# Four edits around the opening of a four-layer graph kernel: a TensorE warm-up, a new order of each block's matmuls, the input's normalise on ScalarE, row loads from step 36

**Profile.** The page is one execution under the profiler, slowest core; times in us unless marked ns, Lnnn a source line. Parts: engine busy times, 40 slices in busy tenths (PEclk is TensorE's granted clock), DMA queues, the critical chain, the costliest instruction groups (busy, mean ns, idle before and its releaser), DMA issues.

```text
span 1134.7 us, 12638 instructions
## 1 busy us (share of the span) xinstructions
PE 1109.1 (98%) x5120; PEld 921.1 (81%) x5120; DVE 732.6 (65%) x847; ACT 665.2 (59%) x638; POOL 0.7 (0%) x6
## 2 busy tenths in 40 slices
PE   4999999999999999999999999999999999999998
PEld 3777888888888888888888888888878888888886
DVE  7999775655665544777666475544547666549985
ACT  5775544443766575676676566666665344437663
POOL 0000000000000000000000000000000000000000
PEclk9999999999999999999999999999999999999999
DMA  9999565654998899878989887889986656548896
GB/s 373 367 369 351 215 226 199 224 219 152 357 392 309 305 333 330 329 265 308 337 315 334 293 331 290 313 319 322 330 296 239 244 193 215 202 170 326 323 358 216
DMA packets 56217, 328.70 MB, mean 290 GB/s; under 512 B 6240, under 2 KB 6240, under 8 KB 24928
## 3 DMA queue, kind: packets, MB, share of 16 engines
q1 hardware_dynamic: 55872, 327.18, 78.6%
q10 hardware_dynamic: 288, 0.72, 0.2%
HBM read 325.78 MB, written 2.10 MB: 289 GB/s over the span
## 4 chain that ended last, share of the span: by engine, by line
PE 84%; DVE 7%; DMA 5%; ACT 2%; issue 1%; SPq 0%; DVEq 0%; ACTq 0%
PE acc L705 26%; PE acc L709 26%; PE acc L706 26%; DVE a_low L537 5%; PE z L672 4%; DMA adj_row<-adj_rows 3%; DMA raw<-adj_blocks 2%; ACT a_high L472 1%; DVE u L594 1%; PE turned L663 1%; PE z L680 1%; ACT adj_row L479 0%; DVE g_low L606 0%; DVE stats L577 0%; ACT y L486 0%
## 5 line engine op out<-in xcount | busy, mean ns | idle before, releaser
L537 DVE TENSOR_TENSOR a_low<-raw,a_high 128x2048 fp32r<-128x2048 f32 x244 | 556.7, 2288 | 294.5 <-ACT a_high L472 294.3
L472 ACT ACTIVATE a_high<-raw 128x2048 fp32r<-128x2048 f32 x244 | 467.1, 1915 | 317.7 <-PE acc L709 273.2
L705 PE MATMUL acc<-a_high,g_high 128*128 128x512 f32 x1536 | 605.2, 394 | 17.6 <-DVE g_low L606 17.6
L709 PE MATMUL acc<-a_low,g_high 128*128 128x512 f32 x1536 | 599.3, 390 | 0.6 <-DVE a_low L537 0.6
L706 PE MATMUL acc<-a_high,g_low 128*128 128x512 f32 x1536 | 598.6, 390 | 0.0
L705 PEld LDWEIGHTS acc<-a_high,g_high 128*128 128x128 f32 x1536 | 289.0, 188 | 75.8 <-DVE g_low L606 18.6
L709 PEld LDWEIGHTS acc<-a_low,g_high 128*128 128x128 f32 x1536 | 288.7, 188 | 63.6 <-DVE a_low L537 3.2
L706 PEld LDWEIGHTS acc<-a_high,g_low 128*128 128x128 f32 x1536 | 289.1, 188 | 57.7
L479 ACT ACTIVATE adj_row<-adj_row 128x1024 f32<-128x1024 f32 x128 | 134.6, 1052 | 59.1 <-DMA adj_row<-adj_rows 58.2
L672 PEld LDWEIGHTS z<-w,y 128*128 128x128 f32 x384 | 49.8, 191 | 6.9 <-ACT y L486 3.2
L672 PE MATMUL z<-w,y 128*128 128x128 f32 x384 | 51.0, 276 | 1.5 <-ACT y L486 1.4
(11 more groups left out here) (30 smaller groups left out, 111.7 us busy)
## 6 DMA issues: line engine op xcount, KB each, us to landing
raw<-adj_blocks SPq DMA_DIRECT2D x244, 1024.0 KB, 6.5
adj_row<-adj_rows SPq DMA_DIRECT2D x128, 512.0 KB, 5.7
x<-x_t SPq DMA_DIRECT2D x8, 256.0 KB, 7.9
out_t<-x SPq DMA_DIRECT2D x8, 256.0 KB, 6.7
w<-weights ACTq DMA_DIRECT2D x1, 448.0 KB, 4.5
b<-biases ACTq DMA_DIRECT2D x1, 256.0 KB, 5.8
```

Source lines behind the costliest of these rows:

```text
L472: nc.scalar.activation(a_high[:, l % SPLIT_SLOTS, :], raw[:, l % RAW_SLOTS, :], ACT.Copy).then_inc(high_split, 1)
L537: nc.vector.tensor_tensor(a_low[:, l % SPLIT_SLOTS, :], raw[:, l % RAW_SLOTS, :], a_high[:, l % SPLIT_SLOTS, :].bitcast(F32), ALU.subtract ...
L705: nc.tensor.matmul(out, g_high[p % 2][:, g_at], high, start=first and k == 0, stop=False)
L709: step = nc.tensor.matmul(out, g_high[p % 2][:, g_at], low, start=False, stop=last and k == KT - 1)
```

**Old kernel.**

| | before |
|---|---|
| time, median of 3 runs | 1140.28 us (1139.57 to 1142.16) |
| profiled execution, own time | 1136.48 us |
| its span | 1134.7 us |
| TensorE (PE) busy | 1109.1 us, 98% |
| VectorE (DVE) busy | 732.6 us, 65% |
| ScalarE (ACT) busy | 665.2 us, 59% |
| moved by DMA | 328.70 MB, mean 290 GB/s |

**Computes.**

```python
# x: 4096 x 128, adj: 4096 x 4096, float32
h = relu(layernorm(x));  x = x + relu(adj @ (h @ kernel0) + bias0)          # one product with adj
h = relu(layernorm(x));  h = relu(adj @ (h @ W1) + b1)
x = x + relu(adj @ (h @ W2) + b2)                                          # two products
h = relu(layernorm(x));  T1 = adj @ h;  T2 = 2 * (adj @ T1) - h            # two products
x = x + h @ K0 + T1 @ K1 + T2 @ K2 + bias2
h = relu(layernorm(x));  x = x + (adj @ h) / rowsum(adj) @ W3              # one product
```

**Change tried.** Ahead of the first step TensorE transposes the identity 40 times into `turned`, which nothing reads. Within a step the eight matmuls with the high part of the block now come first, and the four with its low part after them. For the input (`START`) the normalise step moves to ScalarE, as one activation per 128 columns with scale and bias; VectorE makes the scale and the bias (`scale`). SyncE instead of ScalarE issues the loads of weights and biases, behind the load of block 12; the input's loads after the first get later due times. The row loads are due from step 36 on, one every 2.45 steps, where it was 92 and 2.0. The model of the scheduler has new figures, and so the order of all engines may differ.

```diff
 
-NORM = [("stats", "DVE", 1120, "residual"), ("aggregate", "DVE", 630, "stats"), ("deviation", "ACT", 290, "aggregate"),
-        ("normalize", "DVE", 1550, "deviation"), ("high", "ACT", 620, "normalize"), ("low", "DVE", 690, "high")]
+NORM = [("stats", "DVE", 880, "residual"), ("aggregate", "DVE", 400, "stats"), ("deviation", "ACT", 290, "aggregate"),
+        ("normalize", "DVE", 1300, "deviation"), ("high", "ACT", 620, "normalize"), ("low", "DVE", 690, "high")]
 FRONT = [("evacuate", "ANY", 690, None), ("post", "PE", 900, "evacuate")]
 KEEP = [("transpose", "PE", 440, "normalize"), ("keep", "ACT", 620, "transpose"), ("post_kept", "PE", 900, "keep"),
         ("add_kept", "DVE", 1380, "post_kept")]
 BIAS = [("bias", "DVE", 690, "post"), ("residual", "DVE", 690, "bias")]
 FOLLOW = {
-    START: [("stats", "DVE", 1120, None), *NORM[1:]],
+    START: [("stats", "DVE", 880, None), *NORM[1:3], ("scale", "DVE", 320, "deviation"),
+            ("normalize", "ACT", 1540, "scale"), *NORM[4:]],
     0: FRONT + BIAS + NORM,
     1: FRONT + [BIAS[0], ("high", "ACT", 620, "bias"), ("low", "DVE", 690, "high")],
     2: FRONT + BIAS + NORM + KEEP,
     3: [FRONT[0], ("transpose", "PE", 440, "evacuate"), ("high", "ACT", 620, "transpose"),
         ("low", "DVE", 690, "high"), ("post", "PE", 900, "transpose"), ("add", "DVE", 690, "post")],
-    4: FRONT + [("add", "DVE", 690, "post"), ("stats", "DVE", 1120, "add"), *NORM[1:]],
+    4: FRONT + [("add", "DVE", 690, "post"), ("stats", "DVE", 880, "add"), *NORM[1:]],
     5: FRONT + [("divide", "DVE", 1380, "post")],
...
-QUARTER, LOAD, HIGH, LOW, SAVE, DEGREE, DEGREE_LOAD, LATENCY = 681, 3050, 1920, 2290, 590, 1260, 1525, 150
+QUARTER, LOAD, HIGH, LOW, SAVE, DEGREE, DEGREE_LOAD, LATENCY = 681, 2900, 1920, 2290, 590, 1260, 1900, 150
 SHARED = {"z": {"post", "post_kept"}, "turned": {"transpose"}}
 RELEASE = {"z": {"bias", "add", "divide", "add_kept"}, "turned": {"keep", "low"}}
-DEGREE_FIRST, DEGREE_EVERY = 92, 2.0
+DEGREE_FIRST, DEGREE_EVERY = 36, 2.45
+WARM_UP = 40
...
     def step_due(i):
-        return 4 * QUARTER * i * 1.06
+        return 10000 + 4 * QUARTER * i * 1.05
 
...
                     before.add(("save" if kind == "n" else "evacuate", q, row))
-                before |= {("split_low", l, 0), ("low", p - 1, c)}
+                before |= {("split_high", l, 0), ("low", p - 1, c)}
+            if k == 2:
+                before.add(("split_low", l, 0))
             work(("tile", i, k), "PE", QUARTER, before, step_due(i) + k * QUARTER)
...
+        work(("split_low", l, 0), "DVE", LOW, {("split_high", l, 0)}, when - 1000)
+    work(("small", 0, 0), "DMA", 2000, {("load", 12, 0)}, 0)
+    work(("combine", 0, 0), "DVE", 510, {("small", 0, 0)}, 80000)
     for d in range(TILES * DEGREE_PARTS):
...
-            work(("x", r, 0), "DMA", 800, {("x", ENDED[n - 1][1], 0) if n else None}, 4000 * n - 20000)
+            work(("x", r, 0), "DMA", 800, {("x", ENDED[n - 1][1], 0) if n else None}, step_due(first_use[0, r]) - 24000 if n else 0)
         names = [f[0] for f in FOLLOW[p]]
         if p < 5 and (p + 1, r) in first_use:
-            goal = step_due(first_use[p + 1, r])
+            goal = step_due(first_use[p + 1, r]) - (8000 if p == START else 0)
         else:
...
     free = {"PE": 0.0, "ACT": 0.0, "DVE": 0.0, "DMA": 0.0}
...
                 continue
-            start = max(free[e], when + (0 if step in ("tile", "load", "x", "degree_load") else LATENCY))
+            if step in ("bias", "add_kept") and len(t_users) > 1 and t_users[-2] not in t_read:
+                continue
...
 
-            steps = dict(load=load, x=load_x, degree_load=load_rows)
+            def load_small(_, __):
+                sp.dma_start(w[:], weights).then_inc(small_loaded, 16)
+                sp.dma_start(b[:], biases).then_inc(small_loaded, 16)
+
+            steps = dict(load=load, x=load_x, small=load_small, degree_load=load_rows)
             for _, step, p, r in ORDER["DMA"]:
                 steps[step](p, r)
             for n, (p, r) in enumerate(ENDED[-BLOCKS:]):
...
         def _(act):
-            act.dma_start(w[:], weights).then_inc(small_loaded, 16)
-            act.dma_start(b[:], biases).then_inc(small_loaded, 16)
...
                                      bias=eps[:]).then_inc(std_ready, 1)
+
+            def normalize(p, r):
+                k = parity(p, r)
+                act.wait_ge(scaled, PLACE["DVE"]["scale", p, r])
+                for s in range(KT):
+                    step = nc.scalar.activation(subs(u[:, k, :])[:, s, :], subs(columns(x, r))[:, s, :], ACT.Relu,
+                                                bias=shift[:, k, s:s + 1], scale=rstd[:, k, s:s + 1])
+                step.then_inc(x_normalized, 1)
 
...
+                        act.wait_ge(x_normalized, PLACE["ACT"]["normalize", p, r])
+                    else:
+                        act.wait_ge(normalized, PLACE["DVE"]["normalize", p, r])
                     step = nc.scalar.activation(out, u[:, parity(p, r), :], ACT.Relu)
                 step.then_inc(g_high_ready, 1)
...
                 step.then_inc(moments_ready, 1)
 
+            def scale(p, r):
+                k = parity(p, r)
+                dve.wait_ge(std_ready, PLACE["ACT"]["deviation", p, r])
+                nc.vector.reciprocal(rstd[:, k, :], std[:, k, :]).then_inc(rstd_ready, 1)
+                dve.wait_ge(rstd_ready, PLACE["DVE"]["scale", p, r])
+                nc.vector.scalar_tensor_tensor(shift[:, k, :], moments[:, k, :, 0], -1.0, rstd[:, k, :],
+                                               ALU.mult, ALU.mult).then_inc(scaled, 1)
+
             def normalize(p, r):
...
                     dve.wait_ge(transposed, PLACE["PE"]["transpose", *last])
-                dve.wait_ge(rstd_ready, PLACE["DVE"]["normalize", p, r])
...
 
-            steps = dict(split_low=split_low, evacuate=evacuate, bias=bias, residual=residual, add=add,
-                         stats=stats_of, aggregate=aggregate, normalize=normalize, low=low,
+            steps = dict(split_low=split_low, combine=combine, evacuate=evacuate, bias=bias, residual=residual, add=add,
+                         stats=stats_of, aggregate=aggregate, scale=scale, normalize=normalize, low=low,
                          add_kept=add_kept, divide=divide)
-            for n, (_, step, p, r) in enumerate(ORDER["DVE"]):
-                if n == 24:
-                    combine_weights()
+            for _, step, p, r in ORDER["DVE"]:
...
 
+            pe.wait_ge(identity_made, 1)
+            for _ in range(WARM_UP):
+                nc.tensor.transpose(subs(turned[:])[:, 0, :], identity[:], identity[:])
+
...
                         _, step, q, row = follow.pop(0)
                         steps[step](q, row)
                     high = columns(a_high[:, l % SPLIT_SLOTS, :], k)
-                    low = columns(a_low[:, l % SPLIT_SLOTS, :], k)
                     g_at = slice((c * KT + k) * P, (c * KT + k + 1) * P)
                     if k == 0 and FIRST_STEP[l] == i:
                         pe.wait_ge(high_split, PLACE["ACT"]["split_high", l, 0])
                     nc.tensor.matmul(out, g_high[p % 2][:, g_at], high, start=first and k == 0, stop=False)
                     nc.tensor.matmul(out, g_low[p % 2][:, g_at], high, start=False, stop=False)
+                for k in range(KT):
+                    low = columns(a_low[:, l % SPLIT_SLOTS, :], k)
+                    g_at = slice((c * KT + k) * P, (c * KT + k + 1) * P)
                     if k == 0 and FIRST_STEP[l] == i:
                         pe.wait_ge(low_split, PLACE["DVE"]["split_low", l, 0])
                     step = nc.tensor.matmul(out, g_high[p % 2][:, g_at], low, start=False,
```

More of the change, by code:

```diff
@@ L167, in engine_orders @@
             ("tile", LAST_STEP[l - SPLIT_SLOTS], KT - 1) if l >= SPLIT_SLOTS else None}, when - 5000)
-        work(("split_low", l, 0), "DVE", LOW, {("split_high", l, 0)}, when - 2500)
+        work(("split_low", l, 0), "DVE", LOW, {("split_high", l, 0)}, when - 1000)
+    work(("small", 0, 0), "DMA", 2000, {("load", 12, 0)}, 0)
+    work(("combine", 0, 0), "DVE", 510, {("small", 0, 0)}, 80000)
     for d in range(TILES * DEGREE_PARTS):
@@ L226, in engine_orders @@
     held = {"z": None, "turned": None}
+    t_users, t_read = [], set()
     orders = {e: [] for e in free}
@@ L234, in engine_orders @@
                 continue
-            start = max(free[e], when + (0 if step in ("tile", "load", "x", "degree_load") else LATENCY))
+            if step in ("bias", "add_kept") and len(t_users) > 1 and t_users[-2] not in t_read:
+                continue
+            start = max(free[e], when + (0 if step in ("tile", "load", "x", "small", "degree_load") else LATENCY))
             rank = (start, -1 if e == "PE" and step != "tile" else due[key])
@@ L247, in engine_orders @@
                 held[what] = None
+        if step in ("bias", "add_kept"):
+            t_users.append(key)
```

(16 more changed lines are left out.)

**After the run.** Faster: a run takes 0.61% less time than it did.

| | before | after |
|---|---|---|
| time, median | 1142.16 us (1139.57 to 1146.10, 7 runs) | 1134.94 us (1133.10 to 1137.34, 7 runs) |
| ratio to before, 95% interval | | 0.9939 (0.9920 to 0.9958) |
| profiled execution, own time | 1136.48 us | 1133.10 us |
| its span | 1134.7 us | 1131.3 us |
| PE busy | 1109.1 us | 1117.6 us, of it 7.0 us transposes |

The kernel became faster by 0.6%, 7.2 us beside these runs and some 6 us beside the medians of the kernel before in the experiments (1140.8 to 1141.0). The two traces differ by only 3.4 us: both executions were short ones, that of the kernel before much more so, since all its runs in this study lie between 1135.3 and 1146.9 us. That gap became the main question.

What follows compares the result with a forecast made beforehand. TensorE was taken to bound the kernel, busy 1109.1 us, 98% of the span, with gains only where it idles or runs slowly. 4.5 + 1.7 + 1.5 = 7.7 us saved gave 1132.5 us, range 1127 to 1138.

Steps and rivals of the forecast that it cites:

- the three terms of the opening: Opening, until about 90 us: earlier TensorE start 4.5 us, warmed-up first matmuls 1.7, fewer waits as VectorE stays ahead 1.5.
- TensorE starts near 10.5 us, 4.5 us saved: Opening: first block's load behind fewer loads, high-part matmuls needing no `a_low`; TensorE starts near 10.5 us, saving 4.5 us.
- Warmed up, the first eight matmuls give back 1.7 us: First eight matmuls, 0.43 us apart against 0.225 later: 40 transposes in idle time warm TensorE up, giving back about 1.7 us.
- VectorE stays ahead, 1.5 us: Until about 90 us: eight normalises leave VectorE, about 6 us net; some of 2.6 us of waits goes, counted 1.5 us.
- The rival, that a fuller ScalarE would delay `a_high`: Opening: ScalarE, given about 12 us more over 80 us, delays `a_high`; TensorE waits 8 to 10 us anew: 1142 us.
- From 100 us on 0, give or take 2 us: After the opening: TensorE hardly waits, and earlier row loads only spread traffic; 0, give or take 2 us.

**Why the time came out as forecast, and by other terms than forecast.**

The forecast was 1132.5 us, 7.7 us less; measured were 1134.94 us, 7.2 us less than the kernel before run beside it and some 6 us less than its later medians. The sum held, but by luck: the opening, forecast at 7.7 us, gave 3.2 by its traces, and the rest came from the stretch after it, which was forecast at 0. Two of the three terms of the opening, 6.2 us together, show nowhere in the measured times.

*The main cause* is that TensorE waits less for work that ScalarE and VectorE do in a fixed order, at two places.

The first is the middle, steps 215 to 288, from about 640 to 860 us. Four traces of kernels with the old order took 215.8 to 220.3 us there (mean 218.2), six with the new scheduler's order 213.0 to 213.7 (mean 213.3), which is 4.8 us. Of these, 2.8 us lie in steps 215 to 219, where the copy of a finished block stood behind sums of rows that were still on their way, and TensorE waited for the copy. The other 2.0 us lie in steps 219 to 288. There TensorE waited 1.3 to 2.1 us for finished blocks in each of the four, in two of them behind the same kind of row sum, and in none of the six does a wait show.

The second is the opening. Step 31 began at 108.5 to 109.0 us in three traces of the kernel before, and at 104.1 to 106.3 in five traces of the changed one and of variants that kept the input's normalise on ScalarE (mean 105.6), which is 3.2 us. That the two are apart shows in a kernel with all of the change except the normalise on ScalarE: in its trace it had no lead at step 31 (110.4 us), and its median was still 4.4 us below the kernel before.

About 1.7 us is given back at the end (steps 355 to 383: 84.2 us, before 82.5), most of it around one wait of 1.0 us for VectorE near 1052 us, and some 0.4 us in the other stretches: 4.8 + 3.2 - 1.7 - 0.4 = 5.9 us, against 6 to 7 us between the medians. These sizes are read from a few traces; measured times confirm only parts of them, as told below.

*TensorE starts near 10.5 us, 4.5 us saved:* this term was mis-sized. It started at 12.35 us, and between 12.35 and 14.13 in five traces with the new load order. The step that failed: that matmuls with the high part need no `a_low`. They need `g_low`, and that still stands behind `a_low` in VectorE's order, so the first matmul follows the start of `a_high` by 4.9 us in every kernel. Nor do the microseconds of the start show in the time. With the old loads put back into the changed kernel it fell back to 15.01 us, and the time stayed at 1134.63. A load order like the new one put alone into the kernel before gave 1141.06 us beside 1140.87, but it brought the first matmul forward by only 0.7 us.

*Warmed up, the first eight matmuls give back 1.7 us:* this failed. The transposes end at 8.55 us, the engine idles 3.8 us, and the granted clock is at its lower level (1.2 of 2.4 GHz) from 13.4 us for about eight matmuls: only later than before. In the four other traces with transposes it had fallen before the first matmul. The first step takes 4.41 us with transposes, 4.14 without, 4.47 in the kernel before, and without them the kernel ran 1134.93 us. The Trainium skill's page "TensorE: Matmul & The Clock Gate" (Part 1, What's actually happening) says that the default state is throttled and that activity releases it. The trace agrees, since the first 23 transposes come 0.21 us apart and the last 16 0.11 us; and it adds that the clock can still fall when the engine is busy again after an idle stretch.

*VectorE stays ahead, 1.5 us:* the mechanism was right, and the size is open. With the normalise back on VectorE, that engine is full (19.93 of 20 us between 60 and 80 us), step 25 begins at 90.07 us instead of 85.92, and in that trace the lead of the opening is gone: step 31 begins 4.8 us later than the mean of the five. In time that kernel took 1136.61 us, 1.7 us more than the changed one, with intervals that overlap, and the traced execution was 2.0 us over its median. So the normalise is worth 1.7 us by the medians and up to 4.8 by the trace. The rival, that a fuller ScalarE would delay `a_high`, did not outweigh this: ScalarE rose to 18.36 of 20 us between 60 and 80 us, and the gain stayed. What it cost is open: the lead over the kernel before sank from 4.4 us at step 14 to 2.0 at step 22 before it came back, but with the normalise on VectorE it sank as much, from 1.0 to -2.1 us, so the dip is no sign of ScalarE.

*From 100 us on 0, give or take 2 us:* this was the large miss, and it came from reading one trace. In that execution PE waited 0.2 us for a copy to `y` near 646 us; in two more traces of the same kernel it waited 2.8 and 2.3 us there, then ran at the lower clock, and lost 5.4 and 3.7 us over four steps; with the loads of the opening reordered it waited 2.0 us. The copy stood behind row sums whose rows were still on their way. The same page of the Trainium skill (Part 1, Architectural detail) says that ScalarE's and VectorE's queues are strictly first in, first out; the trace agrees: the copy began 3.5 us after its accumulator was done, right behind the last sum. In the changed kernel the rows ahead of this copy go out earlier beside the blocks, the first of them 8.1 us before ScalarE turns to it and not 5.7, and none of six traces with the new orders shows a wait of over 0.4 us. It is not the steps of the row loads that do it: with them back at step 92, one every 2.0, the order of loads around that place and the time (1134.62 us) are as in the changed kernel. It comes with the scheduler's new figures: run on the host alone, the changed scheduler with the old cost of a row load (1,525) gives the old order there again. No run had the new figures alone, so that they earn the gain of the middle is inferred: with each of the other edits undone by itself, steps 215 to 288 still took 213.0 to 213.7 us. Taking only that one wait from the kernel before gave 1139.11 us, 1.7 us less; in its trace, of an execution 2.7 us over the median, the row sums then held up the next step of ScalarE, and PE waited 2.4 us there.

**What to carry to other kernels.**

Where engines work through fixed orders, a copy that TensorE will wait for should not stand behind work that waits for a DMA; look at what stands ahead of it in its queue, and at what stands behind, since moving the copy alone can move the wait on. Take several traces of a kernel whose runs spread by 1%: a wait of 0.2 us in one of them was 2.8 us in another. An earlier first matmul need not count: here a start 2.7 us later cost nothing that could be measured.

**What the runs showed of the hardware that was not expected.**

- After the transposes and 3.8 us of idling, the granted clock held for the first four matmuls and then fell, while TensorE was at work, for about eight. In mid-kernel all four idle waits of 2.3 to 2.8 us were followed by such slow matmuls, 0.42 us apart instead of 0.23; in steps 215 to 219 waits of 2.3 and 2.8 us so cost 3.7 and 5.4 us. Of four waits of 2.0 to 2.1 us one was followed by slow matmuls (1.99 us, ended at 84.5 us, in the kernel before with the reordered loads), and three were not (2.12 us at 82 us and 2.05 us at 833 us in the first trace of the kernel before, 2.02 us at 648 us with the reordered loads). So the length of a wait alone did not settle it here.
- With the same loads in the same order, ScalarE started on the first block between 7.47 and 9.24 us in five executions.
